# A closing layer, a transpose and a normalization moved in the last two tiles of a fused block

## The diff under test

- In the step of tile 14, TensorE does the closing layer of tile 13 between the first inner layer and the gated layer of tile 15, and no longer after the first block of the inner layer. Its product goes to another bank, `ps_att[1]`.
- The transpose of tile 13's product, its statistics, root, normalization and residual move from the step of tile 14 into that of tile 15.
- ScalarE, VectorE and GpSimd get new orders in both steps. On ScalarE, in the step of tile 14, `silu_rounded` 2 and 3 stand later against the gelus and tanhs of other blocks. In the last step, tile 14's root, normalization and residual stand ahead of the last splits.
- The aggregation of the last tile's statistics is done by halves, right behind each half's statistics.
- At the start, the six warming products become two, and eight products of 64-wide column parts and eight of 64-row parts are added.

```diff
@@ -127,6 +127,9 @@
+        W3_LATE = ps_att[1]
+
+
         LAST_H, LAST_W, LAST_T = [ps_h[1], ps_att[1]], [ps_z[0][1], ps_z[1][0]], [ps_z[1][1], ps_z[0][0]]
@@ -200,6 +203,9 @@
         def z_bank(tile, m, i):
...
             return ps_h[i] if m == 2 and is_number(tile, 0) else ps_z[m % 2][i]
+
+        def w3_bank(tile):
+            return W3_LATE if is_number(tile, TILES - 3) else ps_z[0][1]
         def low_done(layer, tile, m):
@@ -347,25 +353,22 @@
             def without_attention(tile):
-                ahead1, behind = after(tile), before(tile)
-                inverse_root(ahead1, 2)
+                inverse_root(after(tile), 2)
+                for layer in (1, 2):
+                    for m in range(K - 1):
+                        gelu_low(tile, m, layer)
+
+            def last_body(tile):
+                behind, behind2 = before(tile), before(before(tile))
                 gelu_low(tile, 0, 1)
+                inverse_root(behind2, 3)
                 gelu_low(tile, 1, 1)
                 gelu_low(tile, 2, 1)
+                residual2(behind2)
+                gelu_low(tile, 0, 2)
                 inverse_root(behind, 3)
+                gelu_low(tile, 1, 2)
                 residual2(behind)
-                gelu_low(tile, 0, 2)
-                gelu_low(tile, 1, 2)
-                gelu_low(tile, 2, 2)
-
-            def last_body(tile):
-                gelu_low(tile, 0, 1)
-                gelu_low(tile, 1, 1)
-                gelu_low(tile, 2, 1)
-                gelu_low(tile, 0, 2)
-                gelu_low(tile, 1, 2)
-                inverse_root(before(tile), 3)
-                residual2(before(tile))
@@ -382,7 +385,7 @@
             steps(first_body, body, without_attention, last_body, pool.Fori)
-            pool.wait_ge(last_stats, 4)
+            pool.wait_ge(last_stats, 5)
             nc.gpsimd.tensor_tensor(rstd[:, 3, :], var_eps[:, 3, :], neg_half[:], ALU.pow).then_inc(last_rstd, 1)
@@ -419,7 +422,7 @@
             def ffn_scaled(tile):
...
                 wait(act, ffn_ps, count(before(tile)))
-                nc.scalar.activation(ffnT[:], ps_z[0][1][:], ACT.Identity, scale=scales[:, S_3:S_3 + 1]).then_inc(ffnT_done, 1)
+                nc.scalar.activation(ffnT[:], w3_bank(tile)[:], ACT.Identity, scale=scales[:, S_3:S_3 + 1]).then_inc(ffnT_done, 1)
             def ffn_normed(tile):
@@ -505,21 +508,20 @@
             def without_attention(tile):
...
                 gelu(tile, 0, 1)
+                gelu(tile, 1, 1)
+                x2T_rounded(ahead1)
+                gelu(tile, 2, 1)
+                gelu(tile, 3, 1)
                 ffn_scaled(behind)
-                gelu(tile, 1, 1)
-                gelu(tile, 2, 1)
-                x2T_rounded(ahead1)
-                gelu(tile, 3, 1)
                 tanh_half(ahead1, 0)
                 tanh_half(ahead1, 1)
-                ffn_normed(behind)
                 silu_rounded(ahead1, 0)
                 gelu(tile, 0, 2)
+                tanh_half(ahead1, 2)
                 silu_rounded(ahead1, 1)
-                tanh_half(ahead1, 2)
-                silu_rounded(ahead1, 2)
                 gelu(tile, 1, 2)
                 tanh_half(ahead1, 3)
+                silu_rounded(ahead1, 2)
                 gelu(tile, 2, 2)
@@ -527,6 +529,7 @@
             def last_body(tile):
...
                     gelu(tile, m, 1)
+                ffn_normed(before(before(tile)))
                 ffn_scaled(before(tile))
@@ -774,28 +777,31 @@
                 x2_normed(ahead1)
-                ffn_stats(behind)
                 x2T_low(ahead1)
-                ffn_bias(behind)
                 gelu_low(tile, K - 1, 1)
-                silu_gate(ahead1, 0)
-                silu_times(ahead1, 0)
-                silu_gate(ahead1, 1)
-                silu_times(ahead1, 1)
-                ha_low(ahead1, 0)
-                ha_low(ahead1, 1)
-                silu_gate(ahead1, 2)
-                silu_times(ahead1, 2)
-                ha_low(ahead1, 2)
+                for m in range(K - 1):
+                    silu_gate(ahead1, m)
+                    silu_times(ahead1, m)
+                    if m > 0:
+                        ha_low(ahead1, m - 1)
                 silu_gate(ahead1, 3)
                 silu_times(ahead1, 3)
+                ha_low(ahead1, 2)
                 ha_low(ahead1, 3)
...
             def last_body(tile):
-                behind = before(tile)
+                behind, behind2 = before(tile), before(before(tile))
                 gelu_low(behind, K - 1, 2)
+                ffn_stats(behind2)
+                ffn_bias(behind2)
                 gelu_low(tile, K - 1, 1)
                 ffn_stats(behind)
+                dve.wait_ge(ln_rstd[3], count(behind))
+                dve.wait_ge(result_done, count(behind2))
+                for c in range(CHUNKS):
+                    last = nc.vector.tensor_scalar(ffn_n[:, c, :], ps_ffn[:, chunk(c)], mean_var[:, 3, c, 0:1],
+                                                   rstd[:, 3, c:c + 1], sub, mult)
+                last.then_inc(ffn_n_done, 1)
@@ -803,12 +809,6 @@
                     lo_part(hc_lo[:, K - 1, half(h)], h_g[K - 1][:, half(h)], hc_hi[:, K - 1, half(h)], hc_lo_last)
-                dve.wait_ge(ln_rstd[3], count(behind))
-                dve.wait_ge(result_done, count(before(behind)))
-                for c in range(CHUNKS):
-                    last = nc.vector.tensor_scalar(ffn_n[:, c, :], ps_ffn[:, chunk(c)], mean_var[:, 3, c, 0:1],
-                                                   rstd[:, 3, c:c + 1], sub, mult)
-                last.then_inc(ffn_n_done, 1)
@@ -866,12 +866,12 @@
                 last.then_inc(last_stats, 1)
-            dve.wait_ge(last_stats, 2)
-            by_itself(dve, dve_turns)
-            for c in range(CHUNKS):
-                last = nc.vector.bn_aggr(mean_var[:, 3, c, :], stats[:, 3, c, :])
-            last.then_inc(last_stats, 1)
-            dve.wait_ge(last_stats, 3)
+                dve.wait_ge(last_stats, 2 * h + 1)
+                by_itself(dve, dve_turns)
+                for c in (2 * h, 2 * h + 1):
+                    last = nc.vector.bn_aggr(mean_var[:, 3, c, :], stats[:, 3, c, :])
+                last.then_inc(last_stats, 1)
+            dve.wait_ge(last_stats, 4)
             nc.vector.tensor_scalar(var_eps[:, 3, :], mean_var[:, 3, :, 1], eps_col[:], ones[:], add, mult).then_inc(last_stats, 1)
@@ -879,7 +879,7 @@
             dve.wait_ge(stored[1], (TILES // 2 - 1) * 16)
-            dve.wait_ge(last_stats, 5)
+            dve.wait_ge(last_stats, 6)
             dve.wait_ge(last_rstd, 1)
@@ -999,17 +999,20 @@
                 def last_layer(tile):
                     weights_rounded(tile, 3, parts_of(3))
-                    wait(pe, silu_done, count(after(tile), K, K - 1))
+                    if is_number(tile, TILES - 3):
+                        pe.wait_ge(x1_done, TILES)
+                    else:
+                        wait(pe, silu_done, count(after(tile), K, K - 1))
                     for k in range(K):
                         wait(pe, hc_hi_done, count(tile, K, k + 1))
-                        part(ps_z[0][1][:], W_3 + k * P, hc_hi[:, k, :], k == 0, False)
+                        part(w3_bank(tile)[:], W_3 + k * P, hc_hi[:, k, :], k == 0, False)
                         wait(pe, *low_done(2, tile, k))
-                        last = part(ps_z[0][1][:], W_3 + k * P, hc_lo[:, k, :], False, k == K - 1)
+                        last = part(w3_bank(tile)[:], W_3 + k * P, hc_lo[:, k, :], False, k == K - 1)
                     last.then_inc(w3_ps, 1)
...
                 def ffn_transposed(tile):
                     wait(pe, ffnT_done, count(tile))
-                    wait(pe, r_done, TILES if is_number(tile, TILES - 2) or is_number(tile, TILES - 1) else count(after(after(tile))))
+                    wait(pe, r_done, TILES if is_number(tile, TILES - 2) else count(after(after(tile))))
                     transpose4(ps_ffn, lambda c: ffnT[:, chunk(c)]).then_inc(ffn_ps, 1)
...
                 def first_body(tile):
@@ -1061,12 +1064,11 @@
                 def without_attention(tile):
...
                     hidden_layer(tile, 0, 1)
-                    last_layer(behind)
                     hidden_layer(tile, 1, 1)
                     hidden_layer(tile, 2, 1)
-                    ffn_transposed(behind)
                     x2_transposed(ahead1)
                     hidden_layer(tile, 3, 1)
+                    last_layer(behind)
                     gated_layer(ahead1, 0)
@@ -1077,7 +1079,9 @@
                 def last_body(tile):
-                    for m in range(K):
+                    hidden_layer(tile, 0, 1)
+                    ffn_transposed(before(before(tile)))
+                    for m in range(1, K):
                         hidden_layer(tile, m, 1)
@@ -1124,8 +1128,20 @@
+            def keep_parts_warm(turns):
+
+                ident = table[:, C_IDENT:C_IDENT + P]
```

(11 more changed lines are left out.)

## What the kernel has to compute

```python
def attn(x):                                    # causal, decayed, without softmax
    q, k, v = x @ Wq.T + bq, x @ Wk.T + bk, x @ Wv.T
    D = where(i >= j, 0.96875 ** (i - j), 0)
    return ((q @ k.T) * D) @ v

def ffn(x):                                     # ternary weights w, scales s: tlin(x, w, s) = (x @ w.T) * s
    h = silu(tlin(x, w1, s1)) * tlin(x, w2, s2)     # gated layer, 128 -> 512
    h = gelu(tlin(h, h1, sh1))                      # first inner layer, 512 -> 512
    h = gelu(tlin(h, h2, sh2))                      # second inner layer, 512 -> 512
    return tlin(h, w3, s3)                          # closing layer, 512 -> 128

x = x + layernorm(attn(layernorm(x)))
x = x + layernorm(ffn(layernorm(x)))
```

## Where the time went without the edit

| what | value |
|---|---|
| median of 3 runs | 462.32 us (462.30 to 463.11) |
| the profiled execution's own time | 462.35 us |
| its span | 460.5 us |
| TensorE busy | 439.2 us, 95% |
| VectorE busy | 361.7 us, 79% |
| ScalarE busy | 329.8 us, 72% |
| GpSimd busy | 214.7 us, 47% |
| share of TensorE in the chain that ended last | 84% |

### Its profile

The page is one execution under the profiler, slowest core; times in us unless marked ns, Lnnn a source line. Parts: engine busy times, 40 slices in busy tenths (PEclk is TensorE's granted clock), DMA queues, the critical chain, the costliest instruction groups (busy, mean ns, idle before and its releaser), DMA issues.

```text
span 460.5 us, 7962 instructions
## 1 busy us (share of the span) xinstructions
PE 439.2 (95%) x2310; PEld 367.8 (80%) x2310; DVE 361.7 (79%) x1084; ACT 329.8 (72%) x591; POOL 214.7 (47%) x190
## 2 busy tenths in 40 slices
PE   5789899999999999999999999999999999999894
PEld 4677778888888888888888888888888888887683
DVE  5766897888879787888878788797878878787625
ACT  4546577787787777777776778787777877867763
POOL 2526235472643547363454636354454725435343
PEclk9989999999999999999999999999999999999998
DMA  8010000101001010101001010100201010000101
GB/s 313 20 48 23 1 25 0 47 24 48 23 25 45 0 46 23 46 23 45 23 0 55 13 46 23 46 23 0 68 0 46 24 46 1 18 31 0 46 1 46
DMA packets 20102, 15.88 MB, mean 34 GB/s; under 512 B 1008, under 2 KB 17648, under 8 KB 19824
## 3 DMA queue, kind: packets, MB, share of 16 engines
q1 hardware_dynamic: 19792, 15.41, 10.2%
q10 hardware_dynamic: 288, 0.21, 0.2%
HBM read 7.48 MB, written 4.19 MB: 25 GB/s over the span
## 4 chain that ended last, share of the span: by engine, by line
PE 84%; DVE 7%; issue 3%; ACT 3%; POOL 1%; DMA 1%; POOLq 0%; DVEq 0%; ACTq 0%
PE ps_h L963 45%; PE ps_z L963 17%; PE ps_att L920 3%; PE ps_att L941 3%; PE ps_z L894 3%; PE ps_att L931 3%; PE ps_z L905 2%; PE ps_att L933 2%; PE ps_att L912 2%; PE ps_att L894 2%; DVE gate L681 1%; DVE h_a L687 1%; DVE stats L595 1%; DMA x_in<-in_x 1%; DVE xs L623 1%
## 5 line engine op out<-in xcount | busy, mean ns | idle before, releaser
L453 ACT ACTIVATE h_g<-ps_h,scales 128x512 f32<-128x512 f32 x127 | 87.2, 687 | 55.6 <-PE ps_h L963 55.1
L302 POOL TENSOR_TENSOR hc_lo<-h_g,hc_hi 128x512 fp32r<-128x512 f32 x47 | 60.5, 1287 | 99.0 <-ACT hc_hi L455 71.2
L963 PE MATMUL ps_h<-hb_hi,w_hi 128*128 128x512 f32 (+1 forms) x256 | 101.8, 398 | 1.7 <-ACT hc_hi L455 1.7
L963 PE MATMUL ps_h<-ha_lo,w_hi 128*128 128x512 f32 x256 | 100.5, 393 | 1.2 <-DVE ha_lo L610 0.8
L963 PE MATMUL ps_h<-ha_hi,w_hi 128*128 128x512 f32 x256 | 101.6, 397 | 0.0
L963 PE MATMUL ps_h<-hb_lo,w_hi 128*128 128x512 f32 (+1 forms) x256 | 99.4, 389 | 0.0
L296 POOL TENSOR_TENSOR rstd<-var_eps,neg_half 128x4 f32<-128x4 f32 x63 | 63.7, 1011 | 49.2 <-DVE var_eps L607 46.1
L610 DVE TENSOR_TENSOR ha_lo<-h_a,ha_hi 128x512 fp32r<-128x512 f32 x61 | 54.1, 887 | 18.3 <-ACT ha_hi L441 18.3
L302 POOL TENSOR_TENSOR hb_lo<-h_g,hb_hi 128x512 fp32r<-128x512 f32 x48 | 61.7, 1286 | 11.2 <-ACT hb_hi L455 11.2
L441 ACT ACTIVATE ha_hi<-h_a 128x512 fp32r<-128x512 f32 x64 | 40.6, 635 | 28.6 <-DVE h_a L687 28.6
L963 PEld LDWEIGHTS ps_h<-ha_lo,w_hi 128*128 128x128 f32 x256 | 48.1, 188 | 12.0 <-DVE ha_lo L610 1.8
(11 more groups left out here) (124 smaller groups left out, 757.8 us busy)
## 6 DMA issues: line engine op xcount, KB each, us to landing
x_in<-in_x SPq DMA_DIRECT2D x16, 256.0 KB, 2.7
x_late<-x SPq DMA_DIRECT2D x15, 256.0 KB, 2.4
out<-result SPq DMA_DIRECT2D x15, 256.0 KB, 2.6
w_raw<-in_ffn_w SPq DMA_DIRECT2D x2, 1024.0 KB, 8.3
w_raw<-in_ffn_w SPq DMA_DIRECT2D x1, 512.0 KB, 5.3
w_raw<-in_ffn_w SPq DMA_DIRECT2D x1, 256.0 KB, 9.4
out<-result SPq DMA_DIRECT2D x2, 128.0 KB, 1.8
table<-in_table ACTq DMA_DIRECT2D x1, 193.5 KB, 2.8
```

Source lines behind the costliest of these rows:

```text
L302: nc.gpsimd.tensor_tensor(lo[:, m, :], h_g[m][:], hi[:, m, :].bitcast(F32), ALU.subtract).then_inc(lo_done, 1)
L453: nc.scalar.activation(h_g[m][:], ps_h[m % 2][:], ACT.Gelu, scale=s_m).then_inc(done, 1)
L963: return nc.tensor.matmul(out, w, half if exact else half.bitcast(F32), start=start, stop=stop)
```

## Measured

Change in run time: +0.39%.

The changed kernel takes 465.35 us (median of 22 runs, 462.87 to 466.12), and the kernel before, run beside it, 462.94 us (462.30 to 463.88). The ratio is 1.0039, with a 95% interval of 1.0026 to 1.0051: slower, and outside the range of 459.5 to 461.9. The runs lie in two groups: 9 from 462.9 to 464.3 us, 13 from 465.3 to 466.1 us. The median falls into the upper group and is 2.4 us above the kernel before; the means lie 1.8 us apart (464.69 against 462.91), which is what the ratio gives.

What follows compares the result with a forecast made beforehand. TensorE was taken to set the time in the last two tiles; removed 1.73 + 0.5 + 0.3, added 0.7, about 1.8 us less, with 0.1 counted for the new warming products: 460.6 us, range 459.5 to 461.9.

Steps and rivals of the forecast that it cites:

- The holes that should close: TensorE's waits behind tile 15's gated layer: 1.73 us for ScalarE's gelu goes, and most of about 0.55 us, counted 0.5.
- The hole that should grow: TensorE's wait for tile 15's normalized input: 1.2 to 1.5 us against an old 0.63, a loss of about 0.7 us.
- the normalization's length: VectorE's normalization of tile 15's input: 2.08 us from 414.89, ending at 417.0, or 0.3 later beside an earlier GpSimd split.
- a late start as its rival: New warming products start everything 2 us later, only 1.0 us won in last tiles: 463.3 us; slower by over 0.2%: 0.09.
- its own term of 0.1 us: At the start: the new warming products, short but more, may push the first products by some tenths, counted as 0.1 us.
- The term of 0.3 us less: At the end: VectorE's 1.36 us normalization leaves the place ahead of the last statistics, which also wait for TensorE; 0.3 us won.

## Afterwards

### Why the prediction was wrong

It forecast 460.6 us; the change takes 465.35, 2.4 us more than before. The main cause is the move of tile 13's closing layer on TensorE, from behind the first inner block to behind the fourth. With that one call put back, and everything else of the change kept, the kernel took 462.03 us, ratio 0.9983 to the kernel before. The move took 1.81 us of work away from in front of a wait that it had covered, and opened a hole of 2.15 us.

**The holes that should close did close.** The forecast was that the waits of 1.73 and about 0.5 us behind tile 15's gated layer would go, since ScalarE's gelu no longer stands behind a normalization and a waiting rounding. From gated layer to closing layer the stretch fell from 20.72 to 18.76 us, although it holds 0.44 us of transposes more: 2.4 us of waits went, and 2.23 were forecast. This part was right.

**The hole that should grow was seen, but its size was wrong.** The prediction let TensorE wait 1.2 to 1.5 us for tile 15's normalized input; it waited 2.15. The term at fault is the normalization's length, put at 2.08 us or 0.3 more, and measured at 3.03. With the closing layer out of the way the second inner block ends 1.8 us sooner, so GpSimd's second split follows its first without a gap, 2.51 us in one piece, and VectorE's four instructions end only 0.6 us after it. With the closing layer put back there was one split of 1.30 us beside them, and they took 2.08. The trace holds the four one by one: beside one split one of them took 1.31 us and the rest about 0.33, beside two splits two took 1.3 us. The Trainium skill, on the page "SBUF — State Buffer", section "Who interferes with whom", says that a `tensor_scalar` in a mode with two ports and a GpSimd instruction take a shared port pair as a lock, and that the loser blocks. The trace agrees: GpSimd's splits keep their 1.3 us, one VectorE instruction is held for each of them, and VectorE finishes only after them (0.84 us behind one, 0.59 behind two).

**The clock behind the hole was not in the sum at all.** In the profiled execution the granted clock falls to 0.50 for about 3.5 us right after the wait, and the stretch from the transposes to the gated layer takes 5.92 us; in an execution with the same wait and the clock at 1.00, the one with the old warming products put back, it takes 4.30. That is 1.6 us, in some executions and not in others. Both sides of it are measured, but that it sorts the runs into two groups is not shown. With the old warming products at the start, five of ten runs lay 1.0 to 2.6 us above the other five; with the wait filled with warming products too, one of eleven did, and the median was 462.83 and not 463.48 us. The mean granted clock of the single runs of the full change agrees only in part: it is 0.993 or 0.994 in all 9 of the lower group and 0.986 to 0.990 in ten of the upper, but 0.993 in the other three. And with the wait filled but the new start kept, a run without this fall took 465.59 us at a mean of 0.989, so a lower mean can come from elsewhere too. The prediction priced an idle TensorE at its idle time. The Trainium skill, on the page "TensorE: Matmul & The Clock Gate", Part 1, says that a gate halves the clock by how busy TensorE has been lately and that its phase differs from run to run. Three traces with an equal wait, one at 1.00 and two at 0.50 behind it, agree with that; no run here shows the phase itself.

The longer wait (2.15 - 0.63 = 1.52 us) and the clock (1.6) come to 3.1 us; less the 0.44 us of transposes that moved away, and with some 0.2 us for the first products behind the wait, they make the 2.9 us by which that stretch grew. The two traces with and without the moved closing layer tell the same: with it the stretch takes 9.01 us, without it 5.07, and behind the gated layer 18.76 against 19.42 us, so 3.94 - 0.66 = 3.3 us net, of which the clock's 1.6 us come only in some executions. The medians, each against the kernel before run beside it, lie 2.41 + 0.74 = 3.15 us apart.

**The start was mis-sized.** The new warming products were put at 0.1 us. Alone on the kernel before they cost 1.2 us (463.70 against 462.47). The six full products took 2.93 us and ended at 6.54 us, 0.41 before the first real operands were there; the new ones take 4.2 us, end at 8.2 us and left TensorE at its slow pace for about one to two and a half more microseconds in four of five profiled executions. With the old ones that happened in one of three. Of the 1.66 us by which the changed kernel came later to tile 15's normalization, 0.36 is not of the change: the table that the warming products read was there at 3.97 us and not at 3.61, and with the old products put back at 3.96. The prediction saw a late start as its rival, at 2 us, but its own term of 0.1 us has no working: it never set the length of the new products against the 0.41 us that the old ones left free.

**The tail had the wrong sign.** A gain of 0.3 us was forecast from taking a normalization of 1.36 us away from in front of the last statistics. But those wait for TensorE, and TensorE waits for VectorE's last splits. With the normalization earlier, GpSimd's residual of 1.29 us runs beside these splits, which then take 2.26 us instead of 1.5 and hold TensorE up by 0.5 us. The aggregation by halves adds 0.26 us: a wait stands between the two halves' statistics. The term of 0.3 us less was in fact 0.8 us more. With the tail's old order put back the last stretch took 18.80 us, as before, and not 19.58.

What stays open: why the new warming products cost nothing in one profiled execution and up to 1.2 us in others, and what else puts a run in the upper group. A second stretch at the lower clock is one candidate: between 23 and 34 us, in and behind an idle time of TensorE of 3.4 to 4.0 us, the granted clock stood at 0.50 in every profiled execution, for 3.4 us in five of the eight and for 6.8 in three (the full change and both with a filled wait). From the start of TensorE's last group of products before the idle time to tile 0's gated layer it took 9.4 to 10.0 us in the five, and 9.85, 10.10 (the full change) and 11.16 in the three. The closing layer, the start and the tail all put back together were not run.

### What to carry to other kernels

Work that stands in front of a wait pays for it: before moving it, compare the moment at which the engine then arrives with the moment at which its operand is ready, and reckon with the operand's own producer being slowed by whatever moves up beside it. On TensorE a hole of two microseconds may cost nearly twice its length, and not in every run, so look at the granted clock behind the hole and at how the runs are spread, not at one trace. Warming products are work too: those that outlast the wait they fill delay the kernel.

### What was not expected of the hardware

- An equal wait of 2.15 us was followed by a granted clock of 1.00 in one execution and of 0.50 for 3 to 3.5 us in two others (full change, and old tail). With eight products of 128 columns each in the wait it stayed at 1.00 in both profiled executions that had them.
- At the start TensorE runs at the slow pace while the granted clock of the records reads 1.00: 12 instructions in 2.93 us and, a little later, 4 in 0.61.
- At the slow pace 12 full instructions took 2.93 us (0.24 us each), 16 with 64 rows and 128 columns 2.08 us (0.13 each), and 16 with 64-wide column parts 1.12 us (0.07 each).
- VectorE's normalization of 4 x 128 columns took 2.08 us beside one GpSimd split and 3.03 beside two, while the splits kept their length: one instruction in four, then two in four, took 1.3 us and the others about 0.33.
